# One matrix per image and head for the queries of the Grassmann scores, applied inside the attention loop

## What was changed

The Grassmann products are written as q Rq^-1 (Rk^-1)^T k^T. The two inverse factors are multiplied with each other, one block-diagonal 128x128 matrix per image and group of four heads (`pairs`), and applied to the queries alone; both kinds of scores then use the raw keys. The second stage makes the matrices of all images and the new queries of image 0 alone. The new queries of image b+1 are made in the attention loop of image b, one block of 128 queries per block: six f16 products at the end of TensorE's step 3 (`made_ready`), a copy on ScalarE and a subtraction on VectorE in step 4, then a store. The load of keys is halved, the constants are loaded from ScalarE's queue instead of SyncE's, and the gap of the two best logits is taken within the exponential on ScalarE.

```diff
@@ orthonormal_operands
+            for n, images in enumerate((slice(0, 1), slice(1, B))):
+                for h in range(4):
+                    sp.dma_start(rte[h * HD:(h + 1) * HD, images.start * 4:images.stop * 4, h * HD:(h + 1) * HD],
+                                 dr["inv"][h, :, images.start * 4:images.stop * 4]).then_inc(inv_in[n].sem, 16)
+            sp.wait_ge(lo_o.sem, lo_o.done(3))
+            for pr in range(2):
+                for part in range(2):
+                    sp.dma_start(dr["q_new"][0, pr, :, part], qn[pr * 64:(pr + 1) * 64, part]).then_inc(stores.sem, 16)
+            sp.wait_ge(pair_lo.sem, pair_lo.done(4))
+            sp.dma_start(dr["pairs"], parts[:].rearrange("p (b g) k n -> p b (g k n)", b=B)).then_inc(stores.sem, 16)
...
+            pair_low(0, slice(0, CK))
+            for u in range(4):
+                dve.wait_ge(hi_o.sem, hi_o.done(u))
+                c = slice(u % 2 * 512, (u % 2 + 1) * 512)
+                nc.vector.tensor_tensor(qn[:, 1, u // 2, c], ps[(u + 1) % 4][:], qn[:, 0, u // 2, c], ALU.subtract).then_inc(lo_o.sem, 1)
+            for n, pairs in enumerate(PAIRS):
+                pair_low(n + 1, pairs)
...
-            with pe.Fori(0, B // 2) as b2:
-                for s in range(2):
...
-                            for n, (r, part) in enumerate(((rt_hi, 0), (rt_hi, 1), (rt_lo, 0))):
-                                last = pe.matmul(ps[(2 * x + h) % 4][:], r[:, g, :], qt[:, s, part, x, c], start=(n == 0), stop=(n == 2))
+            def pair(n, pairs):
+                for j in range(pairs.start, pairs.stop):
+                    b, c = j // CK, j % CK
+                    last = pe.matmul(ps[n % 4][:, (j - pairs.start) * P:(j - pairs.start + 1) * P], rte[:, b * 4 + c], rte[:, b * 4 + 2 + c],
+                                     start=(j == pairs.start), stop=True, skip_group_check=True)
+                last.then_inc(pair_mm.sem, 1)
...
@@ attention, sync
-            for tile, name in ((ident, "ident"), (w_proj, "w_proj"), (b_proj, "b_proj"), (mix_w, "mix_w"), (bn, "bn"),
...
-                for kind in range(2):
-                    for pr in range(2):
-                        for hp in range(2):
-                            hi = pr * 2 + hp
-                            for part in range(2):
-                                sp.dma_start(keys[hi * HD:(hi + 1) * HD, kind, :, part],
...
+                for pr in range(2):
+                    for hp in range(2):
+                        hi = pr * 2 + hp
+                        for part in range(2):
+                            sp.dma_start(keys[hi * HD:(hi + 1) * HD, :, part],
+                                         dr["keys"][ds(b, 1), hp * HD:(hp + 1) * HD, 0, pr, :, part]).then_inc(k_in.sem, 16)
...
             def refill(b, nxt, to, nb, blk, made):
...
                 queries(b, nb, 1)
+                raw_of(nxt, nb, blk)
+                new_of(to, r0, blk0)
                 behind(b, r0, blk0)
                 piece_of(b, nb)
@@ attention, scalar
                 nc.scalar.copy(s_h[:, k, 0], ps_d[:]).then_inc(dh_done.sem, 1)
                 if routed is not None:
                     scaled(routed)
+                if made is not None:
+                    new_high(made)
                 act.wait_ge(g_mm.sem, g_mm.done(s))
...
+            def new_high(blk):
+                act.wait_ge(new_mm.sem, new_mm.done(blk))
+                act.wait_ge(new_out.sem, new_out.freed(blk, 1))
+                nc.scalar.copy(q_new[:, 0], ps_t[:, 4:6]).then_inc(new_hi.sem, 1)
...
+            for tile, name in ((bn, "bn"), (mix_w, "mix_w"), (mask, "mask"), (conv_b, "conv_b"), (ident, "ident"), (w_proj, "w_proj"),
...
+                act.dma_start(tile[:], a[name]).then_inc(consts.sem, 16)
@@ attention, vector
+            def new_low(blk):
+                dve.wait_ge(new_hi.sem, new_hi.done(blk))
+                nc.vector.tensor_tensor(q_new[:, 1], ps_t[:, 4:6], q_new[:, 0], ALU.subtract).then_inc(new_lo.sem, 1)
...
                     if g == 4 and not first:
                         normalised(blk - 1, not second)
+                    if g == 4:
+                        new_low(blk)
@@ attention, tensor
-                                                        keys[:, kind, hq, kp, mh * 512:(mh + 1) * 512], start=(n == 0), stop=(n == 2))
+                                                        keys[:, hq, kp, mh * 512:(mh + 1) * 512], start=(n == 0), stop=(n == 2))
...
+                if made is not None:
+                    pe.wait_ge(new_lo.sem, new_lo.done(made))
...
+            def made_ready(blk, s):
+
+                pe.wait_ge(raw_in.sem, raw_in.done(blk))
+                pe.wait_ge(pair_in.sem, pair_in.done(blk // NT))
+                pe.wait_ge(pt_done.sem, pt_done.done(s))
+                for c in range(CK):
+                    for n, (w, x) in enumerate(((0, 0), (0, 1), (1, 0))):
+                        last_mm = pe.matmul(ps_t[:, 4 + c], pairs[:, c, w], q_raw[:, x, c], start=(c == 0 and n == 0), stop=(n == 2),
+                                            skip_group_check=True)
+                last_mm.then_inc(new_mm.sem, 1)
...
+                    if g == 3:
+                        made_ready(blk, s - 1)
```

More of the change, by code:

```diff
@@ L421, in orthonormal_operands @@
         LAG = 2
+        PAIRS = [slice(2, 6), slice(6, 10), slice(10, 14), slice(14, 16)]
         g = m.sb("g", [P, HD, HD])
@@ L424, in orthonormal_operands @@
         li = m.sb("li", [P, HD, HD])
-        lt = m.sb("lt", [P, HD, HD])
+        le = m.sb("le", [P, HD, HD])
         lcol = m.sb("lcol", [P, HD, HD])
@@ L438, in orthonormal_operands @@
         w = m.sb("w", [P, HD])
[L439 to L444, removed]
+        rte = m.sb("rte", [P, B * 4, P])
+        parts = m.sb("parts", [P, B * CK, 2, P], F16)
+        q = m.sb("q", [P, 2, CK, N], F16)
+        qn = m.sb("qn", [P, 2, CK, N], F16)
         ps = [m.ps(f"ps{k}", [P, 512]) for k in range(4)]
@@ L456, in orthonormal_operands @@
         stored = m.count("stored", 16)
[L457 to L461, removed]
+        q_in = m.count("q_in", 16 * 4)
+        inv_in = [m.count(f"inv_in{n}", 16 * 4) for n in range(2)]
+        pair_mm = m.count("pair_mm")
+        pair_hi = m.count("pair_hi")
+        pair_lo = m.count("pair_lo")
+        mm = m.count("mm")
         hi_o = m.count("hi_o")
-        lo_o = m.count("lo_o", credit=4)
-        stores = [m.count(f"stores{s}", 16 * 4, credit=1) for s in range(2)]
+        lo_o = m.count("lo_o")
+        stores = m.count("stores", 16 * 5)
         block = ctx.enter_context(nc.Block())
@@ L468, in _ @@
         def _(sp):
-            for s in range(2):
-                stores[s].start(sp)
             sp.dma_start(g[:], dr["gram_m"]).then_inc(loaded.sem, 16)
@@ L473, in _ @@
                 sp.dma_start(top[b * 2 * H:(b + 1) * 2 * H], dr["top_m"][b]).then_inc(loaded.sem, 16)
-            def load_qt(b, s):
+            for pr in range(2):
                 for part in range(2):
-                    for pr in range(2):
[L478 to L484, removed]
@@ L486, in _ @@
-            for s in range(2):
-                load_qt(s, s)
+                    sp.dma_start(q[pr * 64:(pr + 1) * 64, part], dr["q_raw"][0, pr, :, part]).then_inc(q_in.sem, 16)
             sp.wait_ge(out_done.sem, 1)
-            sp.dma_start(dr["rt_m"], lt[:]).then_inc(stored.sem, 16)
+            sp.dma_start(dr["inv_m"], le[:]).then_inc(stored.sem, 16)
             sp.wait_ge(ready.sem, 4)
             sp.wait_ge(stored.sem, 16)
-            for s in range(2):
-                load_rt(s, s)
@@ L519, in _ @@
+            sp.wait_ge(lo_o.sem, lo_o.done(3))
[4 more added lines that the diff above has]
+            sp.dma_start(dr["pairs"], parts[:].rearrange("p (b g) k n -> p b (g k n)", b=B)).then_inc(stores.sem, 16)
+            sp.wait_ge(stores.sem, stores.done(0))
         @block.gpsimd
@@ L528, in _ @@
             nc.gpsimd.memset(mhalf[:], -0.5).then_inc(ready.sem, 1)
-            nc.gpsimd.memset(rt[:], 0.0).then_inc(ready.sem, 1)
+            nc.gpsimd.memset(rte[:], 0.0).then_inc(ready.sem, 1)
             pool.wait_ge(ready.sem, 4)
@@ L550, in _ @@
         def _(dve):
-            lo_o.start(dve)
             steps = {}
@@ L625, in _ @@
             dve.wait_ge(step_done.sem, steps["rbeta"])
[L626 to L646, removed]
@@ new lines, in _, with pair_low @@
+            nc.vector.tensor_tensor(le[:], li[:], rbeta[:].unsqueeze(2).broadcast_to([P, HD, HD]), ALU.mult).then_inc(out_done.sem, 1)
+            def pair_low(n, pairs):
+                dve.wait_ge(pair_hi.sem, pair_hi.done(n))
+                nc.vector.scalar_tensor_tensor(parts[:, pairs, 1], ps[n % 4][:, 0:(pairs.stop - pairs.start) * P].rearrange("p (b n) -> p b n", n=P), GR * GR,
+                                               parts[:, pairs, 0], ALU.mult, ALU.subtract).then_inc(pair_lo.sem, 1)
@@ L648, in _, with pair_high @@
+            pair_low(0, slice(0, CK))
```

(154 more changed lines are left out.)

23 lines of the change are left out of this document (9 added, 14 removed).

## What the kernel has to compute

```python
qkv = (x @ w_qkv.T + b_qkv).reshape(b, n, 3, h, hd).transpose(2, 0, 3, 1, 4)
q, k, v = (qkv[0], qkv[1], qkv[2])
qgr, _ = jnp.linalg.qr(q)
kgr, _ = jnp.linalg.qr(k)
attn_grass = jnp.einsum('bhnd,bhmd->bhnm', qgr, kgr) ** 2 * grassman_scale
dots = jnp.einsum('bhnd,bhmd->bhnm', q, k)
attn_eucl = dots * scale
attn_riem = dots ** 2 * riem_scale
a = jnp.concatenate([attn_eucl, attn_riem, attn_grass], axis=1)
...
a = jnp.einsum('oc,bcnm->bonm', conv_w, a) + conv_b[None, :, None, None]
a = jax.nn.softmax(a, axis=-1)
out = jnp.einsum('bhnm,bhmd->bhnd', a, v)
```

## The kernel as it stood

| | |
|---|---|
| median of 3 runs | 4709.1 us (4708.78 to 4710.11) |
| the profiled execution, its time and span | 4708.81 us, 4707.0 us |
| TensorE busy | 4232.9 us (90%) |
| VectorE busy | 3573.2 us (76%) |
| ScalarE busy | 3182.3 us (68%) |
| GpSimd busy | 2945.7 us (63%) |
| 0 to 446 us (tokens, factorisation): TensorE busy, granted clock | 267.47 us, 0.80 |
| 446 to 575 us (query and key matrices applied) | 58.38 us, 0.71 |
| 2000 to 2450 us (inside attention) | 435.16 us, 1.00 |
| the same 450 us: VectorE, ScalarE, GpSimd busy | 364.88, 350.78, 326.01 us |

### Its profile

How to read it: one execution, slowest core, us unless ns; L and a number is a source line. 1 busy time by engine, 2 the same in 40 slices (tenths; PEclk the granted TensorE clock), 3 DMA queues, 4 the chain that set the end, 5 groups by cost and what they waited for, 6 DMA issues and landing times. The chain is left out here.

```text
span 4707.0 us, 159912 instructions
## 1 busy us (share of the span) xinstructions
PE 4232.9 (90%) x62981; PEld 2674.2 (57%) x62981; DVE 3573.2 (76%) x7409; ACT 3182.3 (68%) x5119; POOL 2945.7 (63%) x1966
## 2 busy tenths in 40 slices
PE   7861389999999999999999999999999999959997
PEld 4530156656665666566656656665666566636665
DVE  6668378878887888788878878887888788846665
ACT  1210278777787787778778777777887777736664
POOL 1124067767776777677767767776777677725555
PEclk9985699999999999999999999999999999979999
DMA  3350810010001000100010010001000100027884
GB/s 110 117 148 22 245 40 17 17 37 22 20 16 42 17 16 18 42 16 18 18 42 16 17 34 27 16 16 42 20 16 17 42 16 18 16 90 173 196 197 112
DMA packets 331949, 249.35 MB, mean 53 GB/s; under 512 B 180103, under 2 KB 292664, under 8 KB 326600
## 3 DMA queue, kind: packets, MB, share of 16 engines
q1 hardware_dynamic: 299816, 210.12, 16.6%
q0 software_dynamic: 28608, 33.86, 3.8%
q10 hardware_dynamic: 3424, 4.07, 0.3%
HBM read 140.63 MB, written 102.57 MB: 52 GB/s over the span
## 5 line engine op out<-in xcount | busy, mean ns | idle before, releaser
L936 POOL TENSOR_TENSOR p_s_l<-p_dd,p_s_h 128x1024 f16<-128x1024 f32 x512 | 1101.2, 2151 | 778.0 <-DVE p_s_h L1141 776.7
L1056 ACT ACTIVATE p_p<-p_ps_a,p_st 128x512 f32<-128x512 f32 x1024 | 705.6, 689 | 722.9 <-DVE p_st L1150 679.2
L938 POOL TENSOR_TENSOR p_s_l<-p_gg,p_s_h 128x1024 f16<-128x1024 f32 x512 | 1100.8, 2150 | 63.5 <-ACT p_gg L1028 63.5
L1360 PE MATMUL p_ps_d<-p_keys,p_q_bd 128*32 128x512 f16 x12288 | 786.0, 390 | 46.6 <-DMA p_keys<-parts_d 29.5
L1360 PE MATMUL p_ps_g<-p_keys,p_q_bd 128*32 128x512 f16 x12288 | 759.9, 382 | 23.2 <-DMA p_keys<-parts_d 22.8
L1145 DVE TENSOR_REDUCE p_mx<-p_ps_a 128x1 f32<-128x512 f32 x1024 | 698.4, 682 | 99.1 <-PE p_ps_a L1381 99.1
L1193 DVE COPY p_pt<-p_ps_t 128x1024 f32<-128x1024 f32 x512 | 622.1, 1215 | 27.8 <-PE p_ps_t L1401 27.8
L1134 DVE TENSOR_TENSOR p_s_l<-p_ps_d,p_s_h 128x1024 f16<-128x1024 f32 x512 | 623.2, 1217 | 21.9 <-ACT p_s_h L1020 14.7
L1381 PE MATMUL p_ps_a<-p_s_h,p_mix_h 64*64 64x512 f16 x6144 | 611.1, 386 | 13.6 <-issue 13.5
L1381 PE MATMUL p_ps_a<-p_s_h,p_mix_l 64*64 64x512 f16 x6144 | 599.8, 378 | 0.0
L1360 PEld LDWEIGHTS p_ps_g<-p_keys,p_q_bd 128*32 128x32 f16 x12288 | 451.2, 137 | 244.9 <-DMA p_keys<-parts_d 28.8
(11 more groups left out here) (215 smaller groups left out, 5819.6 us busy)
## 6 DMA issues: line engine op xcount, KB each, us to landing
p_wt<-weights_d SPq DMA_DIRECT2D x78, 512.0 KB, 3.9
p_rows<-sorted_d SPq DMA_DIRECT2D x39, 520.0 KB, 6.6
qr_qt<-parts_d SPq DMA_DIRECT2D x32, 512.0 KB, 8.6
p_q_bd<-parts_d SPq DMA_DIRECT2D x512, 32.0 KB, 2.2
p_keys<-parts_d SPq DMA_DIRECT2D x128, 128.0 KB, 3.4
all_h<-p_hc SPq DMA_DIRECT2D x64, 128.0 KB, 2.2
v_d<-p_vs SPq DMA_DIRECT2D x64, 128.0 KB, 2.0
parts_d<-p_qt_hi SPq DMA_DIRECT2D x32, 256.0 KB, 3.2
```

What stands on the lines that cost most here:

```text
L936: nc.gpsimd.tensor_tensor(s_l[:, k, 1], dd[:], s_h[:, k, 1], ALU.subtract).then_inc(rl_done.sem, 1)
L938: nc.gpsimd.tensor_tensor(s_l[:, k, 2], gg[:], s_h[:, k, 2], ALU.subtract).then_inc(gl_done.sem, 1)
L1056: nc.scalar.activation(p[:, g % 2, x], ps_a[:, x], ACT.Exp, scale=1 / MX, bias=st[:, 0, g, x:x + 1], accum_out=st[:, 1, g, x:x + 1]).then_ ...
L1360: last_mm = pe.matmul(ps[c * 32:(c + 1) * 32, mh], q_bd[:, g // 4, kind * 4 + qp * 2 + hq].rearrange("p h m -> p (h m)")[:, 2 * (g % 4) + ...
```

## Expected

In attention TensorE's stream was taken to bound, elsewhere the chain. From 4709 us: minus 100 (second stage), 9 (start of attention), 27 (image boundaries), plus 32 (blocks) gives 4605 us, range 4583 to 4632.

## Measured

Change in run time: -2.8%.

The changed kernel takes 4581.8 us (4563.9 to 4586.1, four runs) against 4709.6 us; the ratio is 0.972 (0.970 to 0.975). That is 127.8 us less.

What follows compares the result with a forecast made beforehand.

Steps and rivals of the forecast that it cites:

- Second stage: From the store of the factors to attention's first memset: 132.7 us would shrink to 32 us, saving about 100 us.
- The 32 us allowed for what is left: Rest of the second stage: about 6 us memory hops, 12 first matrix and evictions, 6 many-piece load, 8 stores and barrier.
- Start of attention: Memset to first scores and second kind: constants on ScalarE's queue save 5 us, one kind of keys 3.7, about 9.
- Image boundaries: Loads of the next image's keys in attention: 19 us and some 8 more saved, 27 in the sum.
- the missing second wait: Image boundaries: the wait for the second kind's keys disappears at seven further loads, saving 19 us.
- some 8 more if the slow matmuls behind that pause return to full rate: Image boundaries: matmuls after the wait for the second kind's keys regain full rate, saving some 8 us.
- Blocks: Attention's 64 blocks: products cost about what the two f32 turns cost, 0.36 us; spill 0.15 us; 32 us more in all.
- the new handshake: TensorE, ScalarE and VectorE in each attention block: subtraction waits for the copy, low part 0.6 us later, 0.15 us spills over.
- Experts: Last part of the span; the prediction had the change act on the second and third parts, with no term here.
- The rival of the prediction: Attention blocks: handshake stops the stream 2.2 us per block instead of 0.15, 131 us more, 4736 us; slower given 0.03.

## Looking back

### Why the prediction was right in direction and in its main term, and too high

The main cause of the measured 127.8 us is the second stage, which makes the orthonormal operands. Between the store of the inverse factors and the start of attention the kernel before spent 132.7 us, the changed one 24.3: 108.4 us less. A version of the changed kernel that makes the queries of all eight images in that stage, and nothing in the attention loop, took 68.6 us there. So 64 us come from not transforming the keys, and 44 us from moving seven images' queries behind TensorE's work in attention; that version's loop was 22 us faster and its total 20 us slower. The move is thus worth about 20 us net.

Attention, the third stage, runs 64 blocks of 128 queries, eight for each image, and each block in steps 0 to 7. Point by point, in profiled stretches:

- **Second stage: about 100 us forecast, 108.4 measured.** The mechanism was right. The 32 us allowed for what is left were 24.3. The load of the other images' matrices was given 6 us of its own, but it was done by the time the first image's queries were: TensorE went on from its last query product to the 28 matrix products without a pause (455.91 us).
- **Start of attention: 9 us forecast, 6.8 measured.** 2.8 us by the constants on another queue, not 5, since the set-up on VectorE that waits for them became the last thing ahead of the first scores (TensorE waited for it until 483.2 us). 4.0 us by the missing second wait for keys.
- **Image boundaries: 27 us forecast, 21.4 measured.** At seven image ends TensorE waits in step 6 for the next image's keys. These seven steps, each with the step behind it, fell from 142.9 to 121.4 us. The forecast's 19 us for the missing second wait was right: those seven waits added up to 19 us. Of its "some 8 more if the slow matmuls behind that pause return to full rate" only about 2.4 us came. TensorE still waits 3.4 to 3.6 us for the one kind of keys that is left, and behind that pause both kinds of scores took 2.8 us each at three of the seven ends; at the other four one kind took 2.7 to 2.8 us and the other 1.5 to 2.0. At the first end they took 2.76 us, at a granted clock of 0.50, the 1.2 GHz level, and then 1.49 us at 0.99. With the second copy of the keys loaded again the seven pairs of steps took 150.0 us and attention 31.9 us longer.
- **Blocks: 32 us more forecast, 5 measured. This is the step that failed.** The prediction charged 0.36 us for the six products and 0.15 us for the new handshake, in all 64 blocks, and put what the change takes away from VectorE at nothing. The products cost 0.44 us, near enough: the 64 steps with them grew by 28.2 us. The handshake spilled nothing onto TensorE. The low part of the scores, which the prediction saw delayed by 0.6 us, started 1.27 us into its step (2006.43 to 2007.70) instead of 1.19 (2129.88 to 2131.07), and a block without the new work is 0.41 us shorter, less than the products alone. But a block grew by only 0.10 us, since the change also removes VectorE's subtraction of the two best logits, and the prediction left that out of its sum. That subtraction, on one number per partition, took 1.37 us, because GpSimd was in a 2.13 us operation that reads SBUF and the subtraction ended only with it. It held VectorE ahead of the low part for which TensorE waited, and step 6 lost 0.34 us. Put back into the changed kernel it lengthened attention by 20.4 us and the total by 20 us. Written with one tensor input and a per-partition scalar it took 0.20 us and cost nothing. It cost nothing either in the seven steps in which TensorE waits for keys anyway; the other 57 steps 6 together became 20.0 us shorter. With 3.1 us less in all remaining steps, whose cause stays open, that makes 28.2 - 20.0 - 3.1 = 5 us. Of the 27 us by which the forecast was off here, the subtraction it left out is 20 and the spill that did not come 10; the products were 5 us dearer than charged.
- **Experts: nothing forecast, 8.0 us more in the profile.** The code there is unchanged. Over the six profiles this stretch took 524.1 to 532.7 us, and it was 524.7 before the change and 524.1 with the subtraction put back, so it isn't tied to the new work in the loop. Its cause, and that of the spread among runs of one kernel (4563.9 and 4580.9 us for the changed one), stays open.

The stretches sum as 2.7 + 108.4 + 2.8 + 20.3 - 8.0 = 126.2 us, the difference of the two spans within rounding; the 20.3 us of attention are 4.0 + 21.4 - 5.1. The prediction's 104 lacks 27 in the blocks, 8 in the second stage and 3 before it; it has 6 too much at the boundaries and 2 at the start of attention, and the experts took 8 back. So it is partly luck that the sum is off by no more than 22 to 24 us, since errors of 38 and 16 us stand against each other. The rival of the prediction, a handshake that stops the stream for 2.2 us a block, did not occur: in the step with the new copy (0.40 us) and subtraction (0.42 us), VectorE and ScalarE each still had an idle 0.63 us.

### What to carry to other kernels

Read a diff for what it takes off an engine that feeds the bottleneck, however small the operand: look up each removed instruction's duration in the trace, and if a 128x1 operation takes over 1 us, look at what the engine beside it was doing. Where VectorE must subtract two columns in SBUF while GpSimd works, try the form with one tensor and a per-partition scalar: here it avoided the hold at no cost. Work that sits between stages and is bound by transfers, here 6.3 us an image, can be moved behind a loop of matmuls for the stream time of its products alone, here 0.41 us a block or 3.3 us an image's eight blocks; the gain is the difference, not the whole.

### What the runs showed of the hardware

- A VectorE subtraction with two SBUF inputs of 128x1 took 1.37 us in the kernel before and 1.39 us in the version with the subtraction put back (medians), and in the rows shown it ended within 0.02 us of GpSimd's running 128x1024 operation. In the last block of the kernel before, with no GpSimd operation running, it took 0.14 us. As `tensor_scalar` it took 0.194 to 0.196 us in all 64 blocks. A 128x2 cast from uint32 to f32, with one SBUF input, took 0.50 us and ended within 0.03 us of GpSimd's operation where it met one, and 0.16 us where it did not. A low part of 128x1024 with one input in PSUM ran beside GpSimd's operation in its usual 1.21 us.
- After about 3.5 us without a matmul at an image's start, 24 matmuls took 2.8 us instead of 1.5. Which kinds of scores were hit varied from image to image. At the first such place before, the first took 1.66 us (3.56 us idle ahead of it) and the second 2.79 us (3.31 us idle ahead of it); after, 2.76 and 1.49 us. At three of the seven places after, both took 2.8 us.
